# Four GNN layers on one core: edges dealt to the partitions in runs, layer 1's sums started beside the counting, records sent in a second part

## The chip, the core and the metric

The kernel runs on one core of a Trainium2 chip, in one launch. The metric is the device time in microseconds (us); shown is the median of three runs, and beside it one further execution that a hardware profiler recorded. Engines: PE (TensorE), DVE (VectorE), ACT (ScalarE), POOL (GpSimd), SP (SyncE). SP and ACT issue plain DMAs, POOL the indirect ones, with a list of rows.

## The reference, cut to what matters

A graph of 6250 nodes and 206250 edges, sorted by their target `dst`, goes through four layers, each of the form `x = x + layer(relu(layernorm(x)))`. What the change touches are the sums over edges of the first two layers:

```python
# layer 0: for every edge, a weight from the cosine of Wh[src] and Wh[dst],
# summed by src
Wr, Wc = Wh[row], Wh[col]                     # row = src, col = dst
prop = segment_sum((base * sim)[:, None] * Wc, row)
# layer 1: mean of the edges' own 64 features by dst, then a perceptron
sums = segment_sum(edge_attr_64, dst)
counts = segment_sum(ones(E), dst)
agg = sums / maximum(counts, 1)
```

Layers 2 and 3 sum or take a maximum by `src` as well, so the kernel sorts the edges by `src` once, in front of all layers.

## The kernel before, in words

Edges are worked in units of 512 (`UE`), four tiles (`T`) of 128 edges; 404 units hold all edges and some padding. Stages follow each other, each an own block with a barrier at its end:

`make_constants` loads x (`xs`), zeroes the eight tables `agg_part` and sets `same` to one, on SP's queue, and waits for all of it. `lay_edges` loads src, dst and two weights as rows of 512 edges, turns them with 16 rounds of transposes, so that one unit's edges lie over the 128 partitions, four neighbours in each, and stores them side by side in `KF` and `KB` (bfloat16 high and low part of each node number). `count_edges` makes for each unit two hot tests (DVE compares high and low part of src with a ramp, L331 and L333) and multiplies them on PE (L380) into the histogram of src; from it come each node's first position `start` and the tables `first`, `first_pair`, `last`.

`sort_and_aggregate` walks over the units a second time, in pairs, with two buffers of everything. For a unit, ACT copies its part of KF and KB (L496, L497, L502). PE spreads src and dst over the columns (L531, L539), DVE repeats the hot tests (L583, L585), makes `pick` (L588), `same` (which edges of a tile have the same dst, L593), finds for each edge how many before it in its tile share its dst (L598) or its src (L600), and from dst the `row` of a table (L611); an edge whose dst has come before in the tile goes to a spare row. PE looks the running histogram up tile by tile (L547), adds the tile to it (L549), ACT copies it (L507), and PE sums the features of equal dst (L555), copied by ACT to `sums` (L512). Then POOL issues eight indirect DMAs (L655, L658): for each tile one that adds 128 rows of 65 numbers into one of the eight tables of layer 1 (an "add"), and one that writes 128 records of 20 numbers to their sorted places (a "send"). POOL waits for an add into the same table from the pair before. SP loads features and, beside that, fills `src_rows` and `src_wide` with zeros, two DMAs of 384 KB together a unit (a "fill").

`layer0` then normalises x, projects it to `wh` (`project`, L717 and L728), makes the coefficients and writes two normed tables; `place_rows` scatters wh and marks with 104 indirect DMAs (L795, L798), `unpack_records` reads the records' two columns back (L854), and `layer0_edges` gathers rows for each edge (L1003). Later layers gather in the same way (L1484 in layer 2, L1933 in layer 3).

A helper `Steps` counts an engine's own instructions on a semaphore, and waits by it.

## Time and profile before

| | us |
|---|---|
| median of 3 runs | 13815.9 |
| lowest and highest run | 13810.68, 13832.82 |
| profiled execution, its own time | 13846.36 |
| its span | 13844.6 |

| engine | busy us, share of the span |
|---|---|
| PE | 7380.7, 53% |
| DVE | 6270.3, 45% |
| ACT | 2390.4, 17% |
| POOL | 9308.3, 67% |

The share of busy time is a mean over stages with different limits; what bounds a stage is read from that stage. The idle time of a group of instructions stands with what ended it. "issue" is idle time in which the engine waited for nothing that the profile shows. Times of a timeline count from the start of the span. PEclk is the clock granted to PE, as a share of 2.4 GHz.

### The profile page before, as it was taken

How to read it: one execution, taken by the hardware profiler on the slowest of the kernel's cores; microseconds unless marked ns; L12 is line 12 of the kernel's file. 1: busy time of each engine (PE TensorE's matmuls, PEld its weight loads, DVE VectorE, ACT ScalarE, POOL GpSimd, SP SyncE). 2: the span in 40 equal slices, each digit the busy share in tenths (PEclk: the TensorE clock that was granted, in tenths of full speed). 3: DMA queues.
4: the chain of work that ended last, by engine and by line, in shares of the span. 5: the costliest groups of instructions: out<-in, count | busy, mean ns of one | idle time of the engine just before them, and what ended most of it. 6: DMA issues, size and time to landing. Idle time of an engine off the chain costs nothing. (4 is left out here: it accounts for less than half of the span.)

```text
span 13844.6 us, 171907 instructions
## 1 busy us (share of the span) xinstructions
PE 7380.7 (53%) x38142; PEld 6048.6 (44%) x38142; DVE 6270.3 (45%) x18525; ACT 2390.4 (17%) x6618; POOL 9308.3 (67%) x8457
## 2 busy tenths in 40 slices
PE   3655555555555555336666644111112728888886
PEld 2444444444444444236666642111111425555553
DVE  5744444444444444225555542222223835555552
ACT  0011111111111111001111110000000614444442
POOL 0288888888888888457777751777775027777774
PEclk9999999999999999955565655555555959999996
DMA  1133333333333333243333321333333916666663
GB/s 57 22 58 57 59 57 59 57 59 57 58 58 57 59 57 59 32 108 99 99 100 99 101 65 61 93 92 91 93 92 104 314 51 174 177 181 174 179 177 81
DMA packets 1540429, 1290.96 MB, mean 93 GB/s; under 512 B 922639, under 2 KB 1117156, under 8 KB 1537966
## 3 DMA queue, kind: packets, MB, share of 16 engines
q1 hardware_dynamic: 943742, 728.42, 18.9%
q0 software_dynamic: 451200, 297.17, 15.7%
q10 hardware_dynamic: 145440, 264.83, 5.2%
q8 instruction: 20, 0.33, 0.0%
q14 instruction: 27, 0.22, 0.0%
HBM read 762.72 MB, written 526.79 MB: 93 GB/s over the span
## 5 line engine op out<-in xcount | busy, mean ns | idle before, releaser
L655 POOL DMA_INDIRECT agg_part<-sums,row x1616 | 2533.4, 1568 | 1078.3 <-ACT rec L502 586.5
L547 PE MATMUL picks<-hist_now,pick 104*128 104x64 f32 x3232 | 1091.5, 441 | 1994.0 <-ACT hist_now L507 1953.1
L1933 POOL DMA_INDIRECT l_q<-node_wide,l_idx x1616 | 1682.8, 1041 | 548.8 <-issue 459.7
L1003 POOL DMA_INDIRECT l_q<-normed_rows,l_idx x1616 | 1641.4, 1016 | 575.8 <-issue 492.1
L658 POOL DMA_INDIRECT records<-rec,place x1616 | 1577.7, 976 | 492.6 <-issue 492.6
L1484 POOL DMA_INDIRECT l_q<-node_rows,l_idx x1616 | 1524.7, 943 | 508.9 <-issue 492.2
L547 PEld LDWEIGHTS picks<-hist_now,pick 104*128 104x128 f32 x3232 | 829.4, 317 | 2180.9 <-ACT hist_now L507 2161.8
L1505 PE MATMUL l_qt<-ident,l_q 128*128 128x128 f32 x808 | 225.4, 435 | 1622.3 <-DMA l_q<-node_rows,l_idx 1622.3
L614 DVE CUSTOM_DVE_ANT_0 junk<-picks,shot_lo 128x64 f32<-128x64 f32 x1616 | 265.8, 221 | 1563.6 <-PE picks L547 1563.6
L1551 DVE TENSOR_TENSOR_SCAN l_a<-l_marks,l_a,l_vt 128x512 f32<-128x512 bf16 x202 | 258.5, 1280 | 1446.8 <-PE l_qt L1505 1446.8
L1505 PEld LDWEIGHTS l_qt<-ident,l_q 128*128 128x128 f32 x808 | 144.7, 217 | 1703.1 <-DMA l_q<-node_rows,l_idx 1703.1
L555 PE MATMUL total<-attr,same_dst 128*128 128x65 f32 x3232 | 787.4, 422 | 6.1 <-SPq L483 4.1
L2101 DVE TENSOR_TENSOR_SCAN l_seg<-l_marks,l_seg,l_msg 128x512 f32<-128x512 bf16 x404 | 519.5, 1286 | 568.2 <-ACT l_msg L2039 536.1
L555 PEld LDWEIGHTS total<-attr,same_dst 128*128 128x128 f32 x3232 | 736.7, 333 | 7.9 <-issue 7.1
L1022 PE MATMUL l_qt<-ident,l_q 128*128 128x128 f32 x808 | 225.0, 434 | 913.2 <-DMA l_q<-normed_rows,l_idx 913.2
L1969 PEld LDWEIGHTS l_pre<-ident,l_q 128*128 128x128 f32 x3232 | 406.6, 198 | 648.0 <-DMA l_q<-node_wide,l_idx 607.0
L1969 PE MATMUL l_pre<-ident,l_q 128*128 128x128 f32 x3232 | 486.6, 296 | 316.4 <-DMA l_q<-node_wide,l_idx 315.7
L600 DVE SCALAR_TENSOR_TENSOR junk<-src_row,kf,below 128x128 f32<-128x128 f32 x1616 | 558.6, 346 | 0.0
L583 DVE TENSOR_TENSOR shot_hi<-kb,count_hi 128x416 bf16<-128x416 bf16 x404 | 239.3, 592 | 695.7 <-ACT kf L497 695.7
L1022 PEld LDWEIGHTS l_qt<-ident,l_q 128*128 128x128 f32 x808 | 144.4, 215 | 930.5 <-DMA l_q<-normed_rows,l_idx 573.5
L502 ACT COPY rec<-kf 128x12 f32<-128x12 f32 x404 | 81.1, 201 | 2677.0 <-DMA records<-rec,place 2676.9
L507 ACT COPY hist_now<-hist 104x64 f32<-104x64 f32 x1616 | 342.7, 212 | 1060.4 <-PE hist L549 1060.4
(345 smaller groups left out, 17753.0 us busy)
## 6 DMA issues: line engine op xcount, KB each, us to landing
src_wide<-row_zeros SPq DMA_DIRECT2D x404, 256.0 KB
l_vr<-src_rows SPq DMA_DIRECT2D x404, 256.0 KB, 3.3
l_vr<-src_wide SPq DMA_DIRECT2D x404, 256.0 KB
seg_wide<-l_ob ACTq DMA_DIRECT2D x404, 256.0 KB
src_rows<-row_zeros SPq DMA_DIRECT2D x404, 128.0 KB
l_marks<-same_as_before SPq DMA_DIRECT2D x404, 128.0 KB, 3.1
seg_rows<-l_ob ACTq DMA_DIRECT2D x202, 256.0 KB, 2.1
u_dram<-l_u ACTq DMA_DIRECT2D x202, 256.0 KB, 2.8
```

Source lines behind the costliest of these rows:

```text
L547: t.matmul(picks[:, k * LO:(k + 1) * LO], pick[s][:, k * P:(k + 1) * P], table[k % 2][:, :], start=True, stop=True).then_inc(S["picked"], 1)
L555: mm = t.matmul(total[:, k * (D + 1):(k + 1) * (D + 1)], same[:, k, :], attr[s][:, k, :], start=True, stop=True)
L600: last = v.scalar_tensor_tensor(junk_rank[:, k, :], src_row[:, k * P:(k + 1) * P], kf[s][:, k, 0:1], c.below[:, :], ALU.is_equal, ALU.mult ...
L655: nc.gpsimd.indirect_dma_start(c.agg_parts[n], bass.IndirectOffsetOnAxis(row[s][:, k:k + 1], 0), sums[s][:, k, :], None, compute_op=ALU.ad ...
L658: nc.gpsimd.indirect_dma_start(c.records, bass.IndirectOffsetOnAxis(place[s][:, k:k + 1], 0), rec[s][:, k, :], None).then_inc(S[f"rec_out{ ...
L1003: nc.gpsimd.indirect_dma_start(q[g.s][:, k, h * (D + 1):(h + 1) * (D + 1)], None, c.normed_rows[h], bass.IndirectOffsetOnAxis(idx[g.s // 2 ...
L1022: t.transpose(by_tile(qt[g.s2][:, :])[:, k, :], q[g.s][:, k, 1:1 + 2 * D], c.ident[:, :])
L1484: nc.gpsimd.indirect_dma_start(q[g.s][:, k, h * D:(h + 1) * D], None, c.node_rows, bass.IndirectOffsetOnAxis(idx[g.s // 2][:, h, g.s2 * T ...
L1505: mm = t.transpose(by_tile(qt[g.s][:, :])[:, k, :], q[g.s][:, k, :], c.ident[:, :])
L1933: nc.gpsimd.indirect_dma_start(q[g.s][:, k, :], None, c.node_wide, bass.IndirectOffsetOnAxis(idx[g.s // 2][:, g.s2 * T + k:g.s2 * T + k + ...
L1969: mm = t.matmul(by_tile(pre[g.s2][:, :])[:, k, :], q[g.s][:, k, :], c.ident[:, :], start=False, stop=True, skip_group_check=True)
L2101: v.tensor_tensor_scan(seg[g.s2][:, :], marks[g.s][:, :], msg[g.s2][:, :], seg[1 - g.s2][:, UE - 1:UE], ALU.mult, ALU.add).then_inc(S["seg ...
```

## The change

Edges are dealt to the partitions in runs: partition p holds edges 1611 p to 1611 p + 1610, and the 42 left over stand in a last column. So the loads are plain rows, no transposes are needed, a tile is one column of 128 edges from distant parts of the list, and there are 403 units. KF and KB hold each field by itself. The edge loads go out on ACT's queue ahead of the zeroing of the tables, and only POOL's first add waits for the latter. The node work of layer 0 moves to the front (`layer0_nodes`, the old lines up to the normed tables).

The sort becomes two parts. `count_and_aggregate` counts all 403 units and does the adds of 269 of them (`AU`: units 0 to 267 and the last), with eight tables and four buffers; one round of its loops is four units of adds and six of counting, and SP's fills are all in here. `place_edges` sends the records of all 403 units with three buffers (for a unit, `ready` makes the hot tests, the pick and the ranks, `settle` the place), and does the adds of the other 134 (`AG`), one after every three units, with four tables and one buffer. In the lookups, the tile's count now comes ahead of the pick. `place_and_unpack` has the scatters and the unpacking in one block.

A cut of the diff, most removed lines left out since they stand above (`At(q, s, m)` stands for number m q + s, `late(d)` for "not among the first d"):

```diff
+ROWS = E // P
+LASTP = E - P * ROWS
+CT = ROWS + 1
+SU = CT // T
+AG = SU // 3
+AU = 2 * AG + 1
+AQ = AG // 2
...
+            nc.vector.memset(c.raw_i[0][:, ROWS:CT], N)
+            nc.vector.memset(c.raw_i[1][:, ROWS:CT], N)
+            nc.vector.memset(c.raw_w[0][:, ROWS:CT], 0.0)
+            st.done(nc.vector.memset(c.raw_w[1][:, ROWS:CT], 0.0))
+            st.done(nc.vector.memset(c.units[:, :], 1.0))
+            st.done(nc.vector.memset(c.zeros[:, :], 0.0))
...
+        @block.scalar
+        def _(act):
+            act.wait_ge(step, 2)
+            for source, place in zip((c.src, c.dst, c.edge_weight, c.edge_weight_n2), c.raw_i + c.raw_w):
+                act.dma_start(place[:, 0:ROWS], source[0:P * ROWS].rearrange("(p r) -> p r", p=P))\
+                   .then_inc(c.edges_in, 16)
+                act.dma_start(place[0:LASTP, ROWS:CT], source[P * ROWS:E].rearrange("(p r) -> p r", r=1))\
+                   .then_inc(c.edges_in, 16)
+            act.wait_ge(step, 4)
             for t in range(TABLES):
-                sp.dma_start(c.agg_parts[t].rearrange("(p r) d -> p (r d)", p=P), zeros[:, :]).then_inc(filled, 16)
-            sp.wait_ge(filled, 16 * (TABLES + 1))
+                act.dma_start(c.agg_parts[t].rearrange("(p r) d -> p (r d)", p=P), c.zeros[:, :])\
+                   .then_inc(c.tables_zero, 16)
+            act.dma_start(c.same[0:EP, :].rearrange("(p r) o -> p (r o)", p=P), c.units[:, :])\
+               .then_inc(c.tables_zero, 16)
...
+def rows_of_unit(table, u, full=T):
+    return table[0:P * ROWS, :].rearrange("(p r) d -> p r d", p=P)[:, bass.ds(u * T, full), :]
...
+        attr, sums = (many_of(4, n, [P, T, D + 1]) for n in ("attr", "sums"))
+        kb = many_of(2, "kb", [P, 2, T], BF16)
+        hot_lo, hot_hi = many_of(3, "hot_lo", [P, T, LO], BF16), many_of(3, "hot_hi", [P, T, HI], BF16)
...
+        def landed(eng, g, ago):
+            for k in range(T):
+                eng.wait_ge(tables_out[T * (g.s % 2) + k], 16 * (2 * g.q + g.s // 2 + 1 - ago // 2))
...
+            def body(i):
+                for s in range(4):
+                    load(At(i, s, 4))
+                    fill(At(i, s, 6).n)
...
+            def give(g):
+                act.wait_ge(S["summed"], g.n + 1)
+                if g.late(4):
+                    landed(act, g, 4)
+                a.copy(sums[g.s][:, :, :], total[g.s % 2][:, 0:T * (D + 1)].rearrange("p (k d) -> p k d", k=T))\
+                    .then_inc(S["sums_copied"], 1)
...
+            def unit(g):
+                st = Steps(dve, S["step"], PER * g.n)
+                dst = KF[:, 2, tiles(unit_of(g))]
+                dve.wait_ge(S["dst_up"], g.n + 1)
+                if g.late(2):
+                    dve.wait_ge(S["summed"], g.n - 1)
+                v.tensor_tensor(same[g.s % 2][:, :, :], dst_row[g.s % 2][:, :].rearrange("p (k e) -> p k e", k=T),
+                                spread(dst, P), ALU.is_equal).then_inc(S["same_made"], 1)
+                dve.wait_ge(S["same_made"], g.n + 1)
+                for k in range(T):
+                    last = v.tensor_tensor_reduce(junk[:, k, :], same[g.s % 2][:, k, :], c.below[:, :], 1.0, 0.0, ALU.mult,
+                                                  ALU.add, dup[:, k:k + 1])
+                last.then_inc(S["dup_made"], 1)
+                st.run(v.tensor_tensor(t0[:, :], c.spare_row[:, :], dst, ALU.subtract))
+                dve.wait_ge(S["dup_made"], g.n + 1)
+                st.run(v.scalar_tensor_tensor(t0[:, :], dup[:, :], 0.0, t0[:, :], ALU.is_gt, ALU.mult))
+                if g.late(4):
+                    landed(dve, g, 4)
+                v.tensor_tensor(row[g.s][:, :], t0[:, :], dst, ALU.add).then_inc(S["row_made"], 1)
...
+            def hots(m):
+                if m.late(3):
+                    dve.wait_ge(S["counted"], m.n - 2)
+                v.tensor_tensor(hot_hi[m.s % 3][:, :, :], spread(KB[:, 0, tiles(m.n)], HI),
+                                spread_mid(c.count_hi[:, :], T), ALU.is_equal)
+                v.tensor_tensor(hot_lo[m.s % 3][:, :, :], spread(KB[:, 1, tiles(m.n)], LO),
+                                spread_mid(c.count_lo[:, :], T), ALU.is_equal).then_inc(S["hots_made"], 1)
+            def body(i):
+                for s in range(4):
+                    unit(At(i, s, 4))
+                    hots(At(i, s, 6))
...
+            def unit(g):
+                pool.wait_ge(S["sums_copied"], g.n + 1)
+                pool.wait_ge(S["row_made"], g.n + 1)
+                if g.late(2):
+                    landed(pool, g, 2)
+                waited(pool, S["pool_waited"])
+                for k in range(T):
+                    n = T * (g.s % 2) + k
+                    nc.gpsimd.indirect_dma_start(
+                        c.agg_parts[n], bass.IndirectOffsetOnAxis(row[g.s][:, k:k + 1], 0), sums[g.s][:, k, :],
+                        None, compute_op=ALU.add).then_inc(tables_out[n], 16)
...
+def place_edges(c, KF, KB, start):
...
+            def body(i):
+                for s in range(3):
+                    r = At(i, s, 3)
+                    if r.late(3):
+                        sp.wait_ge(S[f"rec_out{s}"], 64 * i)
+                    waited(sp, S["sync_waited"])
+                    sp.dma_start(rec[s][:, :, 0:DE], rows_of_unit(c.edge_attr_16, r.n)).then_inc(S[f"rec_in{s}"], 16)
+                if used(i):
+                    sp.wait_ge(S["summed"], i)
+                else:
+                    sp.wait_ge(S["begun"], 1)
                 waited(sp, S["sync_waited"])
+                sp.dma_start(attr[:, :, 0:D], rows_of_unit(c.edge_attr_64, i + (AU - 1))).then_inc(S["attr_in"], 16)
...
+            def tables(r):
+                for k in range(T):
+                    act.wait_ge(S["added"], T * r.n + k + 2)
+                    if k or r.late(1):
+                        act.wait_ge(S["picked"], T * r.n + k)
+                    a.copy(table[(k + 1) % 2][:, :], hist[0:HI, 0:LO]).then_inc(S["hist_copied"], 1)
...
+            def look_up(r):
+                pe.wait_ge(S["pick_made"], r.n + 1)
+                if r.late(1):
+                    pe.wait_ge(S["picks_read"], r.n)
+                for k in range(T):
+                    pe.wait_ge(S["hist_copied"], T * r.n + k + 1)
+                    t.matmul(h, hot_hi[r.s][:, k, :], hot_lo[r.s][:, k, :], start=False, stop=True,
+                             skip_group_check=True).then_inc(S["added"], 1)
+                    t.matmul(picks[:, k * LO:(k + 1) * LO], pick[r.s][:, k * P:(k + 1) * P],
+                             table[k % 2][:, :], start=True, stop=True).then_inc(S["picked"], 1)
...
+            def body(i):
+                for s in range(3):
+                    r = At(i, s, 3)
+                    spread_rows(r + 1)
+                    if s == 0:
+                        spread_dst(i)
+                    look_up(r)
+                    if s == 2:
+                        sum_up(i)
...
+            def settle(r):
+                dve.wait_ge(S["picked"], T * (r.n + 1))
+                for k in range(T):
+                    last = v.tensor_tensor_reduce(junk_pick[:, k, 0:LO], picks[:, k * LO:(k + 1) * LO],
+                                                  hot_lo[r.s][:, k, :], 1.0, 0.0, ALU.mult, ALU.add,
+                                                  base[r.s][:, k:k + 1])
+                last.then_inc(S["picks_read"], 1)
+                dve.wait_ge(S["picks_read"], r.n + 1)
+                dve.wait_ge(S["rows_read"], r.n + 1)
+                if r.late(3):
+                    dve.wait_ge(S[f"rec_out{r.s}"], 64 * r.q)
+                v.tensor_tensor(place[r.s][:, :], rank[r.s][:, :], base[r.s][:, :], ALU.add)\
...
+            def body(i):
+                for s in range(3):
+                    r = At(i, s, 3)
+                    ready(r + 1)
+                    settle(r)
+                    if s == 1:
+                        unit(i)
...
+                pool.wait_ge(S["place_made"], r.n + 1)
+                pool.wait_ge(S["rec_filled"], r.n + 1)
+                pool.wait_ge(S[f"rec_in{r.s}"], 16 * (r.q + 1) + (16 if isinstance(r.q, int) and r.n == SU - 1 else 0))
+                waited(pool, S["pool_waited"])
+                for k in range(T):
+                    nc.gpsimd.indirect_dma_start(
+                        c.records, bass.IndirectOffsetOnAxis(place[r.s][:, k:k + 1], 0), rec[r.s][:, k, :],
+                        None).then_inc(S[f"rec_out{r.s}"], 16)
...
+            def add(i):
+                pool.wait_ge(S["sums_copied"], i + 1)
+                pool.wait_ge(S["row_made"], i + 1)
+                if used(i):
                     for k in range(T):
+                        pool.wait_ge(tables_out[k], before + 16 * i)
+                waited(pool, S["pool_waited"])
+                for k in range(T):
+                    nc.gpsimd.indirect_dma_start(
+                        c.agg_parts[k], bass.IndirectOffsetOnAxis(row[:, k:k + 1], 0), sums[:, k, :],
+                        None, compute_op=ALU.add).then_inc(tables_out[k], 16)
...
+            def body(i):
+                for s in range(3):
+                    send(At(i, s, 3))
+                add(i)
...
+def place_and_unpack(c, rows, marks, coupling):
...
+            sp.wait_ge(mids, 2)
+            sp.wait_ge(c.spot_sem, c.spotted)
+            sp.dma_start(c.src_rows[1:2, :], mid[:, :]).then_inc(put, 16)
+            sp.wait_ge(put, 16)
...
+                    make_constants(c)
+                    with own_semaphores(c):
+                        layer0_nodes(c, nodes, ins[7], ins[8], ins[10], ins[11])
+                        lay_edges(c, KF, KB)
+                with own_semaphores(c):
+                    count_and_aggregate(c, KF, KB, start)
+                with own_semaphores(c):
+                    place_edges(c, KF, KB, start)
             with own_semaphores(c):
-                lay_edges(c, KF, KB)
-                count_edges(c, KB, start)
-            with own_semaphores(c):
-                sort_and_aggregate(c, KF, KB, start)
-        with own_semaphores(c):
-            layer0(c, ins[7], ins[8], ins[10], ins[11])
+                layer0(c, nodes)
```

## Rows read from the trace of the kernel before

**Rows 1.** The page, section 2: POOL's busy tenths in 40 equal slices.

```profile
POOL 0288888888888888457777751777775027777774
```

**Rows 2.** Groups by line, whole span: count, busy us, mean ns, idle us before, releaser.

```profile
L655 POOL DMA_INDIRECT agg_part<-sums,row x1616 | 2533.4, 1568 | 1078.3 <-ACT rec L502 586.5 <-issue 491.8
...
L1003 POOL DMA_INDIRECT l_q<-normed_rows,l_idx x1616 | 1641.4, 1016 | 575.8 <-issue 492.1 <-ACT l_idx L1080 83.6
L658 POOL DMA_INDIRECT records<-rec,place x1616 | 1577.7, 976 | 492.6 <-issue 492.6
L1484 POOL DMA_INDIRECT l_q<-node_rows,l_idx x1616 | 1524.7, 943 | 508.9 <-issue 492.2 <-ACT l_idx L1513 16.7
```

**Rows 3.** Timeline of one unit, 2990 to 3003: start us, us, engine, idle before.

```profile
2990.03 1.56 POOL L655 DMA_INDIRECT agg_part<-sums,row  x1 [0.30 <-issue]
...
2990.56 0.59 DVE L583 TENSOR_TENSOR shot_hi<-kb,count_hi 128x416 bf16<-128x416 bf16 x1 [1.61 <-ACT kf L497]
...
2991.83 1.06 PE L539 MATMUL dst_row<-identb,kb 128*128 128x128 bf16 x8
2991.90 0.98 POOL L658 DMA_INDIRECT records<-rec,place  x1 [0.30 <-issue]
...
2993.18 1.57 POOL L655 DMA_INDIRECT agg_part<-sums,row  x1 [0.30 <-issue]
...
2996.50 0.17 DVE L611 TENSOR_TENSOR row<-srt,kf 128x4 int32<-128x4 f32 x1 [0.43 <-DMA agg_part<-sums,row]
...
2998.82 0.69 PE L547 MATMUL picks<-hist_now,pick 104*128 104x64 f32 x2 [0.37 <-ACT hist_now L507]
...
2999.87 0.69 PE L547 MATMUL picks<-hist_now,pick 104*128 104x64 f32 x2 [0.30 <-ACT hist_now L507]
...
3000.44 1.94 PE L555 MATMUL total<-attr,same_dst 128*128 128x65 f32 x8
```

**Rows 4.** Stretches: length, busy us of each engine, PEclk, DMA share, GB/s.

```profile
0.00:56.00 56.00, 0.00 (x0) 0.00 (x0) 8.46 (x14) 0.41 (x1) 1.90 (x13) 1.00 0.77 295
56.00:162.00 106.00, 0.00 (x0) 0.00 (x0) 1.71 (x4) 0.88 (x1) 0.00 (x0) 1.00 0.09 31
...
208.00:549.00 341.00, 224.87 (x1616) 170.68 (x1617) 340.70 (x808) 0.00 (x0) 0.00 (x0) 1.00 0.00 0
...
574.00:5685.00 5111.00, 2737.39 (x16117) 2474.32 (x16115) 2276.84 (x12900) 662.91 (x3221) 4111.11 (x3232) 1.00 0.36 58
```

**Rows 5.** Timeline, 5810 to 6030: first and last of 104 scatters, unpacking, first gather.

```profile
5813.71 0.96 POOL L795 DMA_INDIRECT src_rows<-l0n_wh,first_pair  x1 [128.92 <-ACTq L770]
...
5943.71 0.95 POOL L798 DMA_INDIRECT same_as_before<-l0n_zero,first  x1 [0.30 <-issue]
...
5954.86 51.02 SPq L854 DMA_DIRECT2D unpack<-records  x4
...
6028.28 0.98 POOL L1003 DMA_INDIRECT l_q<-normed_rows,l_idx  x1 [83.62 <-ACT l_idx L1080]
```

**Rows 6.** Timeline of the layout, 180 to 200.

```profile
185.18 3.04 DVE L292 TENSOR_TENSOR KB<-KF,lay_i 128x1616 bf16<-128x1616 f32 x1
...
194.90 1.84 DVE L294 SCALAR_TENSOR_TENSOR lay_z<-lay_z,lay_a 128x1616 f32<-128x1616 f32 x1
```

**Rows 7.** Line 655: from issue to landing.

```profile
DMA to landing us min/median/max: 3.0/3.2/4.6
```

**Rows 8.** Timeline, 606 to 610, DVE and POOL.

```profile
607.82 0.59 DVE L583 TENSOR_TENSOR shot_hi<-kb,count_hi 128x416 bf16<-128x416 bf16 x1 [2.97 <-ACT kf L497]
...
607.89 1.37 POOL L658 DMA_INDIRECT records<-rec,place  x1 [0.30 <-issue]
```

**Rows 9.** Line 717, its matmuls in layers 0 and 2: ns min/median/max, first and last start.

```profile
L717 PE MATMUL pj_up<-ident,l0n_h x52: 392/421/422, 5719.0 to 5752.3; 128*64 128x128 f32 x52
...
L717 PE MATMUL pj_up<-ident,l2n_h x52: 393/421/422, 8517.6 to 8552.0; 128*64 128x128 f32 x52
```

**Rows 10.** Stretch 8500 to 8560, columns as in rows 4.

```profile
8500.00:8560.00 60.00, 41.33 (x183) 33.01 (x184) 14.28 (x22) 7.51 (x13) 1.82 (x2) 0.50 0.05 11
```

More of the change, by code:

```diff
@@ L369, in _ @@
[L369 to L387 removed]
+            st.run(v.tensor_tensor(n0[:, :], n0[:, :], c.has[:, :], ALU.mult))
@@ new lines, in _, with body @@
+            stage(at(1, 3))
+            fill(at(0, 3))
+            def body(i, last=False):
+                stage_dst(i)
+                for s in range(3):
+                    r = At(i, s, 3)
+                    if not (last and s == 2):
+                        stage(r + 2)
+                    tables(r)
+                    fill(r + 1)
+                    if s == 2:
+                        give(i)
+            body(0)
+            with act.Fori(1, AG - 1) as i:
+                body(i)
@@ L517, in _ @@
+            body(AG - 1, last=True)
+            tables(at(SU - 1, 3))
         @block.tensor
@@ L575, in _ @@
[L575 to L592 removed]
+            PER = 2
@@ L621, in unit @@
+                v.tensor_tensor(row[:, :], t0[:, :], dst, ALU.add).then_inc(S["row_made"], 1)
                 assert st.n == PER
[L623 to L635 removed]
```

797 lines of the change are left out of this document (417 added, 380 removed).

## The prediction

> **What bounds the kernel now.** I read the slices of the page first: POOL is busy in eight tenths of every slice from the third to the sixteenth, and in three later stretches [rows 1]. What it does there is in the groups of instructions: 1616 adds into the tables of layer 1 and 1616 sends of records, and the idle time before them is almost all "issue", 0.30 us between two of POOL's own instructions [rows 2]. The one real wait, 586.5 us, is the start. The timeline of a unit in the middle has add and send in turn without a hole [rows 3]: (2533.4 + 491.8 + 1577.7 + 492.6) / 404 = 12.61 us a unit, 5096 us in all. An add is 3025.2 / 1616 = 1.872 us, a send 2070.3 / 1616 = 1.281 us, gaps included. PE is busy 54% of that stage and DVE 45% [rows 4], so the stage is POOL's.
>
> Then the stretches in which POOL has nothing to do [rows 4, 5]: 0 to 574, where the tables are zeroed (to 56), the edges loaded (to 162, with DMA at 0.09 of its capacity), laid out (to 208) and counted (to 549, DVE busy throughout); 5685 to 5814, the nodes of layer 0; and after 104 scatters (131 us) the unpacking, 5945 to 6028 [rows 5]. The first gather of layer 0 starts at 6028.28; behind it nothing is changed, so the sum is made up to there.
>
> **The change part by part.**
>
> *Number of POOL instructions.* 403 units in place of 404: 1612 x 1.872 + 1612 x 1.281 = 5083 us, 13 less. No add becomes cheaper: a tile still needs 128 rows sent. All gain has to come from POOL's empty stretches.
>
> *Start.* The xs memset is now first, edge loads go out on ACT's queue before the zeroing, and only POOL's first add waits for the tables. xs and edges are 1.6 + 3.3 MB; at the 295 GB/s of the first stretch [rows 4] 17 us, so the first block ends at about 24. The node stage follows: 129 us of idle POOL before its first scatter, of which I take 9 for the landing and the change of block (10.2 at 5944.7), all from [rows 5], so 120; 7 more because its weights load beside the zeroing: 151. The layout took 46, a good third of it 16 rounds of transposes that are gone; DVE now works on unit stride, where three operands took 1.84 us against 3.04 with a stride of 4 [rows 6]. I take 21, and 3 for a load and the block: 175. Then 14 for a change of block and the first unit, out of the 25 that stood between 549 and 574 with the histogram's tail in them: 189. Bounds: 170, if blocks follow without loss, and 235, if xs gets through only when the zeroing is done (56 before). Before: 574.
>
> *First part, 269 units of adds only.* POOL 4 x 1.872 = 7.49 us a unit, 2014 us. Under it must fit: on PE the spreading of dst (1.06), the sums (1.94) [rows 3] and 1.5 units of counting (224.87 / 404 = 0.56 each [rows 4]), 3.8 us; on DVE at most all its work of an old unit, 2276.84 / 404 = 5.6, and half a pair of hot tests more (0.84 a pair [rows 4]), 6.1 us. So counting costs nothing, covered by POOL; uncovered it is the 341 us of before. SP adds 1.5 fills a unit: 0.72 MB in 7.49 us, 97 GB/s against 295 seen. An add waits for that of two units before: issued at 5.6 us of its unit, it may take 9.4 us from issue; it takes 3.2, at most 4.6 [rows 7]. Four buffers of sums let DVE and ACT run three units ahead. Ends at 2203.
>
> *Between the parts.* The histogram's tail, 10 us of small steps, runs while POOL is on its last units, since DVE is ahead. POOL waits for the last landing (3.2 - 1.6), the end of the block with its semaphores (8) and the first place, which needs hot tests, two spreads and four lookups (12): 22, so 2225. Bounds 15 and 40.
>
> *Second part, 134 rounds of three sends and one add.* POOL 12 x 1.281 + 4 x 1.872 = 22.86 us a round, with the last unit 3069 us: 5294. PE in a round: three times 0.5 + 1.06 + 4 x 1.05 (the step from tile to tile in the lookups of before [rows 3]), and 1.06 and 1.94 once: 20.3. That is an upper bound, since the table's copy no longer waits behind the pick. DVE at most 3 x 5.6 = 17. The add has one buffer only: its landing comes 1.6 us after POOL has gone on to three sends (15.4 us), and DVE, which waits for it with row, has after the first two sends' places are made still 8.6 us for the third, of which it needs about 5; ready of the next unit and ACT's copies stand behind that wait, with a round's time. Nothing shows, but PE has only 10% in hand.
>
> *After it.* 9 us to the next block: 5303. 104 scatters, 131 us: 5434. Unpacking (73 us) now runs beside them on SP and DVE and costs nothing; uncovered it is 73. From the last scatter to the first gather 10.2 as now [rows 5] and 1.4 for staging: 5446. Before 6028. So far 582 us less.
>
> *What is given back.* DVE and POOL disturb each other. A send that began at 607.89, 0.07 us into a hot test, took 1.37 us in place of 0.98 [rows 8]: held to 0.13 us before the test's end. The gathers of layer 0 average 1016 ns against 943 in layer 2, whose DVE does less beside them [rows 2]. In the sort of before it hardly ever hits, because DVE keeps a fixed rhythm with POOL: its hot test begins 0.5 us after an add has begun [rows 3]. The new order shifts this. In the first part DVE is released by a landing, 3.3 us after the start of a unit's last add [rows 3], that is 1.45 us into POOL's next unit; row takes 0.2, and the hot test of 0.59 stands at 1.6 to 2.2, while POOL's second add starts at 1.87: a hit of about 0.2 us, and in the fourth unit, with three pairs of tests, two. 5 x 0.2 x 67 = 67 us. In the second part I see no such lock; at a random phase a test of 0.59 and one of 0.42 cost 0.075 + 0.029 us at a mean distance of 1.43 us ((d - 0.13)^2 / 2 over the distance), x 403 = 42, and the short reductions 11. Together 120. Bounds: nothing, as before, and 806 x 0.39 = 314, every test a hit.
>
> The Trainium skill, "SBUF — State Buffer", section "Who interferes with whom", says that a DVE instruction with two SBUF inputs contends with GpSimd's reads, and that the later of the two is blocked until the other ends. By that rule an overlap costs the whole rest of the DVE instruction, about 0.1 us more than the row shows, some 60 us more in all; the trace agrees that it happens, and shows that it spares the sort of before.
>
> **The sum.** 189 + 2014 + 22 + 3069 + 9 + 131 + 12 = 5446; with 120 given back 5566 against 6028, 462 less. Against the profiled execution's own time, 13846.4 (span 13844.6 and 1.8 around it), 13384. That execution is 30 us, 0.2%, above the median of the runs shown; I take most of this off: 13360. A difference of 0.2%, 28 us, is about what a measurement here can tell from none.
>
> **TensorE's clock** is no term. The column says 1.00 in the sort [rows 4], but the same transposes of line 717 take 421 ns after it, at 5719, and at 8517, where the stretch is granted 0.50 [rows 9, 10]. So the PE durations above are already those of the lower level, 1.2 GHz, and can only become shorter.
>
> **The rivals.**
> 1. *The rhythm stays clear* (15%): no test meets a start of POOL. For it: 1616 sends of before have a mean of 976 ns. Against it: the hot tests are now 1.5 a unit, at a place worked out to hit. Time 13360 - 120 = 13240. At the other end, with every test a hit (3%), 13550.
> 2. *The second part is bound by the lookup chain* (8%): PE's 20.3 us and four or five handoffs between PE, ACT and DVE that nothing hides. Each us over 22.86 a round costs 134; at 24.7 a round 250: 13610. For it: PE stands waiting for ACT in each tile of the lookups [rows 3]; against it: PE's bound is made with that step in it.
> 3. *The adds land late* (3%), and this ends slower. Before, a tile of 128 neighbours in sorted order had few different targets, and most rows went to adjacent spare rows; now all 128 go to distant rows, with more fill traffic beside them. From 9.4 us of landing on POOL waits; each further us costs 134. It decides against the change from 9.4 + 462 / 134 = 12.8 us, four times the 3.2 of now; at 15 it is 14110. Against it: of 1616 landings none is above 4.6 [rows 7].
> 4. *The start gains less* (5%): edges or xs wait behind the zeroing and the first add comes at 235 or later, and the gap is 40: 13425 and up.
> 5. *The counting is not hidden* (2%): it outlasts the adds. At 341 us against 2014 this can hardly be; 13700.
>
> My case, 64%: 13360, its own range 13300 to 13440. Range for 8 in 10: from rival 1's 13240, less a little for a faster layout, 13225, to 13500, which takes in rival 4 and part of the strong hits; beyond are rivals 2, 3 and 5. Faster by over 0.2%: all but rival 3 and a little, 0.95; same 0.01; slower 0.04.
>
> **What would show it.** First add near 189; 7.5 to 7.8 us a unit with "issue" alone before the adds, some of which take 1.7 to 1.9 us where a hot test runs; the last add of the first part near 2270; a round of 23 to 23.3 us; unpacking inside the scatters; first gather near 5566. Wrong would be: POOL waiting for tables, place or sums; a landing above 9; a round above 24 us; or adds that keep 1.57 throughout.

## The result: faster by 4.25%, and 116 us below the forecast time

The changed kernel takes 13244.2 us in the median of 4 runs (13197.7 to 13248.5), the kernel before 13820.9 in the same company (13810.7 to 13832.8): ratio 0.9575, 95% interval 0.9556 to 0.9594. Forecast was 13360 with a range from 13225 to 13500; the time lies in that range, near its low end, but below the 13300 to 13440 of "my case". It stands where rival 1 stood (13240), although rival 1 is not what happened.

The page of the changed kernel, section 2, POOL's busy tenths, which answer to [rows 1]. POOL now works from the first slice, without the hole before layer 0.

```profile
POOL 3888887777777777777777607777772137777773
```

Groups by line: count, busy us, mean ns, idle us before and its releaser. They answer to [rows 2]; L583 are the adds of the first part, L875 and L887 sends and adds of the second, L1266 and L1762 the gathers of layers 0 and 2.

```profile
L583 POOL DMA_INDIRECT agg_part<-ag_sums,ag_row x1076 | 1716.2, 1595 | 506.1 <-issue 324.7 <-ACT ag_sums L412 178.9 <-DMA agg_part<-ag_sums,ag_row 2.1
L1266 POOL DMA_INDIRECT l_q<-normed_rows,l_idx x1616 | 1597.0, 988 | 503.4 <-issue 492.2 <-ACT l_idx L1343 11.2
L875 POOL DMA_INDIRECT records<-pl_rec,pl_place x1612 | 1578.7, 979 | 506.0 <-issue 411.5 <-ACT pl_rec L673 50.3 <-DVE pl_place L827 44.2
L1762 POOL DMA_INDIRECT l_q<-node_rows,l_idx x1616 | 1524.9, 944 | 508.5 <-issue 492.2 <-ACT l_idx L1791 16.3
L887 POOL DMA_INDIRECT agg_part<-pl_sums,pl_row x536 | 840.8, 1569 | 163.4 <-issue 123.4 <-DVE pl_place L827 39.9
```

Two things are to be read here. First, the wait of 586.5 us for the start has become 178.9, and little has taken its place: 2.1 us for landings (7 gaps of the usual 0.30), 11.2 ahead of layer 0, and 15.0 us between the two parts, which stand in the 44.2 on L875. The rest of those 44.2 and all of the 50.3 are 96 and 165 gaps of 0.30 us each, as long as the gap called "issue"; a send that had really waited would show more. Second, the durations moved: adds went from 1568 to 1595 ns in the first part, sends from 976 to 979, and the gathers of layer 0 the other way, from 1016 to 988.

Stretches of the changed kernel, columns as in [rows 4]: constants, nodes of layer 0, layout, first part, the gap, second part, the scatters. The zeroing of the tables and the edge loads run on beside the nodes.

```profile
0.00:25.00 25.00, 0.00 (x0) 0.00 (x0) 8.26 (x17) 0.00 (x0) 1.91 (x13) 1.00 0.79 253
25.00:155.00 130.00, 37.24 (x156) 30.17 (x156) 33.05 (x32) 17.11 (x25) 0.00 (x0) 1.00 0.65 131
155.00:174.00 19.00, 0.00 (x0) 0.00 (x0) 18.64 (x14) 7.30 (x5) 0.00 (x0) 1.00 0.00 0
181.00:2225.00 2044.00, 918.66 (x5887) 843.48 (x5884) 882.97 (x4034) 126.54 (x534) 1716.20 (x1076) 1.00 0.61 112
2225.00:2240.00 15.00, 8.68 (x63) 7.98 (x63) 7.21 (x35) 2.00 (x13) 0.03 (x2) 1.00 0.15 18
2240.00:5314.00 3074.00, 1947.28 (x11757) 1760.52 (x11756) 1656.96 (x9635) 569.83 (x2674) 2419.46 (x2148) 0.50 0.20 21
5323.00:5455.00 132.00, 7.93 (x99) 7.74 (x96) 4.56 (x11) 0.00 (x0) 100.21 (x104) 0.53 0.60 139
```

The end of the sort, timeline; [rows 5] has the same places before. The scatters begin 8.96 us after the last send, the records are unpacked from 5322.22 on beside them, and the first gather of layer 0 follows the last scatter by 11.23 us, where it waited 83.62.

```profile
5312.94 0.95 POOL L875 DMA_INDIRECT records<-pl_rec,pl_place  x1 [0.30 <-issue]
...
5322.22 0.85 SPq L1095 DMA_DIRECT2D unpack<-records  x1
5322.85 0.96 POOL L1105 DMA_INDIRECT src_rows<-l0n_wh,first_pair  x1 [8.96 <-ACTq L1084]
...
5453.66 0.96 POOL L1107 DMA_INDIRECT same_as_before<-l0n_zero,first  x1 [0.30 <-issue]
...
5465.85 0.98 POOL L1266 DMA_INDIRECT l_q<-normed_rows,l_idx  x1 [11.23 <-ACT l_idx L1343]
```

The forecast of the profiled execution was 13384; it took 13248.5, 135.5 less. By the steps of the sum (us):

```
step                              forecast   measured   difference
start, to the first add              189       181.1       -7.9
first part (2014 + 67 given back)   2081      2044.0      -37.0
between the parts                     22        15.0       -7.0
second part (3069 + 53)             3122      3073.9      -48.1
to the first scatter                   9         9.0        0.0
104 scatters                         131       131.8       +0.8
to the first gather of layer 0        12        11.2       -0.8
sum: first gather at                5566      5465.8     -100.2
gathers of layer 0                2133.5      2089.2      -44.3
all behind them                                            +9.0
```

The first gather of layer 0 comes 562.4 us earlier than before (5465.85 against 6028.28). The first add gains 393.1 us (574.13 to 181.06), and the wait ahead of the scatters 120.0 (128.92 to 8.96). The wait behind them gains 72.4 (83.62 to 11.23). The two parts together take 22.2 us more than the one sort of before (5132.8 against 5110.7), and the scatters 0.8 more.

### The profile page after: what moved, and what is told of

It reads as the page before. It is cut to its first block and busy times, and to the rows that moved or that the text cites. A ratio compares the mean times of both kernels' runs of the same rounds, so it can differ in the third digit from the quotient of the medians.

```text
span 13246.8 us, 175748 instructions
## 1 busy us (share of the span) xinstructions
PE 7272.4 (55%) x38034; PEld 5998.3 (45%) x38034; DVE 6171.1 (47%) x18466; ACT 2427.1 (18%) x6611; POOL 9299.0 (70%) x8449
## 5 line engine op out<-in xcount | busy, mean ns | idle before, releaser
L583 POOL DMA_INDIRECT agg_part<-ag_sums,ag_row x1076 | 1716.2, 1595 | 506.1 <-issue 324.7
L1266 POOL DMA_INDIRECT l_q<-normed_rows,l_idx x1616 | 1597.0, 988 | 503.4 <-issue 492.2
L875 POOL DMA_INDIRECT records<-pl_rec,pl_place x1612 | 1578.7, 979 | 506.0 <-issue 411.5
L1762 POOL DMA_INDIRECT l_q<-node_rows,l_idx x1616 | 1524.9, 944 | 508.5 <-issue 492.2
L752 PE MATMUL pl_picks<-pl_table,pl_pick 104*128 104x64 f32 x3224 | 1028.5, 438 | 0.0
L887 POOL DMA_INDIRECT agg_part<-pl_sums,pl_row x536 | 840.8, 1569 | 163.4 <-issue 123.4
L752 PEld LDWEIGHTS pl_picks<-pl_table,pl_pick 104*128 104x128 f32 x3224 | 878.5, 333 | 0.0
L460 PE MATMUL ag_hist<-ag_hot_lo,ag_hot_hi 128*104 128x64 bf16 x1612 | 223.2, 279 | 1096.1 <-DVE ag_hot_lo L520 1096.1
L460 PEld LDWEIGHTS ag_hist<-ag_hot_lo,ag_hot_hi 128*104 128x104 bf16 x1612 | 169.9, 194 | 1163.8 <-DVE ag_hot_lo L520 1163.8
L732 PE MATMUL pl_hi_row<-identb,pl_kb 128*128 128x128 bf16 x1612 | 251.8, 312 | 615.9 <-DVE pl_pick L806 615.4
L512 DVE TENSOR_TENSOR ag_row<-ag_t,KF 128x4 int32<-128x4 f32 x269 | 44.0, 163 | 1110.5 <-DMA agg_part<-ag_sums,ag_row 1110.3
L750 PE MATMUL pl_hist<-pl_hot_lo,pl_hot_hi 128*104 128x64 bf16 x1612 | 460.5, 286 | 135.0 <-ACT pl_table L682 128.0
L453 PE MATMUL ag_total<-ag_attr,ag_same 128*128 128x65 f32 x2152 | 515.0, 418 | 0.6 <-DMA ag_attr<-in_edge_attr_dram 0.6
```

The source lines that it names most:

```text
L453: mm = t.matmul(total[g.s % 2][:, k * (D + 1):(k + 1) * (D + 1)], same[g.s % 2][:, k, :], attr[g.s][:, k, :], start=True, stop=True)
L460: mm = t.matmul(h, hot_hi[m.s % 3][:, k, :], hot_lo[m.s % 3][:, k, :], start=False, stop=True, skip_group_check=True)
L583: nc.gpsimd.indirect_dma_start(c.agg_parts[n], bass.IndirectOffsetOnAxis(row[g.s][:, k:k + 1], 0), sums[g.s][:, k, :], None, compute_op=AL ...
L750: t.matmul(h, hot_hi[r.s][:, k, :], hot_lo[r.s][:, k, :], start=False, stop=True, skip_group_check=True).then_inc(S["added"], 1)
L752: t.matmul(picks[:, k * LO:(k + 1) * LO], pick[r.s][:, k * P:(k + 1) * P], table[k % 2][:, :], start=True, stop=True).then_inc(S["picked"], 1)
L875: nc.gpsimd.indirect_dma_start(c.records, bass.IndirectOffsetOnAxis(place[r.s][:, k:k + 1], 0), rec[r.s][:, k, :], None).then_inc(S[f"rec_ ...
```

## The experiments

"Changed kernel" is the changed kernel's first profile, unless said otherwise. All ratios are to the kernel before, run on the same chip in the same group of runs.

**How far one execution is from the next.** The changed kernel a second time:

> The changed kernel itself, in the company of the variants: 13245 us within 0.2%, and in the profile the same places as before: first add of layer 1 at 181, end of the first part 2225, second part 3074 us, first gather of layer 0 near 5466. Rival: places drift by tens of us between executions, and then no variant of under 0.5% can be read from a profile.

13275.8 us, ratio 0.9603 (0.9582 to 0.9623). First add at 181.9, first part 2052.1, gap 15.0, second part 3076.1, layer 0's gathers 2118.8, where the first profile had 2089.2. So between these two profiles the stages of the sort differ by up to 8 us, and layer 0's by 30. The kernel before a second time:

> The kernel before once more with a profile, to see what of the 44 us that layer 0's gathers lost (2133.5 us before, 2089 to 2119 in eleven executions of the new order) belongs to the kernel. Theory A (the phase in which DVE meets POOL there differs from execution to execution): here also a value between 2090 and 2135, not 2133 again. Rival B (it is a property of the kernel before): 2130 to 2137. The sort of layer 1 stays at 5110 us, since it was held nowhere.

Ratio to itself 1.0005 (0.9990 to 1.0021). Sort 5110.2 us (5110.7 in the first profile), layer 0's gathers 2135.2 (2133.5). That is rival B's number. In the twelve other executions with a profile, all of the new order, layer 0's gathers took 2089 to 2119. Two profiles of the old order against twelve of the new (mean 2106) speak for 28 us that belong to the new order and not to the execution. Which of its differences brings them, no run shows.

**Counting set apart.** DVE makes all hot tests ahead of the first unit of adds, and PE all counts. `tests(i)` are the six pairs of tests of a round.

```diff
                 for s in range(4):
                     unit(At(i, s, 4))
-                    hots(At(i, s, 6))
-                for s in range(4, 6):
-                    hots(At(i, s, 6))
...
+            tests(0)
+            with dve.Fori(1, AQ) as i:
+                tests(i)
+            hots(at(SU - 1, 6))
             body(0)
             with dve.Fori(1, AQ) as i:
                 body(i)
```

> All counting is done ahead of the first add, in the same block; the first part then has adds alone. Theory A (counting costs nothing under the adds but the stretch it gives them): first add at 181 + 341 = 522, first part from 2044 to about 2006 us because no test meets a start, kernel 303 us longer, plus or minus 45 for layer 0's own phase. Rival B (counting under the adds costs POOL nothing at all): 341 longer. Rival C (counting holds up DVE beside the adds): first part well under 2000.

13579.5 us, ratio 0.9814 (0.9796 to 0.9831). First add at 518.3, first part 2005.9 us with a mean of 1560 ns. Theory A holds: the counting was hidden. It costs 337 us where nothing covers it; under the adds it costs the 38 us by which it stretches the first part (46 by the second profile).

**Four tables in place of eight.**

```diff
-                if g.late(2):
-                    landed(pool, g, 2)
+                if g.late(1):
+                    for k in range(T):
+                        pool.wait_ge(tables_out[k], 16 * g.n)
...
-                    n = T * (g.s % 2) + k
+                    n = k
```

> First part with four tables of sums in place of eight (all units add into tables 0 to 3, each waits for the landing of the unit before). Theory A (the landing, 3.0 to 3.3 us from issue, reaches 1.45 us beyond the end of the last add and the gap): 1.45 to 1.6 us more a unit, 390 to 430 us in the first part, all of it as POOL waiting for a landing. Rival B (the landing falls mostly under the waits that are there anyway): under 100 us.

13988.6 us, ratio 1.0104 (1.0084 to 1.0123): this one edit turns the gain into a loss. The first part takes 2758.5 us, 2.66 us more a unit, where 1.45 to 1.6 were expected. The timeline shows where the rest is; L584 are the adds, L512 is row, which DVE makes when the same four adds have landed:

```profile
1487.87 0.16 DVE L512 TENSOR_TENSOR ag_row<-ag_t,KF 128x4 int32<-128x4 f32 x1 [6.71 <-DMA agg_part<-ag_sums,ag_row]
...
1488.63 1.75 POOL L584 DMA_INDIRECT agg_part<-ag_sums,ag_row  x1 [2.60 <-DMA agg_part<-ag_sums,ag_row]
...
1494.40 1.56 POOL L584 DMA_INDIRECT agg_part<-ag_sums,ag_row  x1 [0.30 <-issue]
...
1498.94 0.16 DVE L512 TENSOR_TENSOR ag_row<-ag_t,KF 128x4 int32<-128x4 f32 x1 [8.07 <-DMA agg_part<-ag_sums,ag_row]
...
1499.72 1.73 POOL L584 DMA_INDIRECT agg_part<-ag_sums,ag_row  x1 [3.76 <-DMA agg_part<-ag_sums,ag_row]
```

DVE goes on 4.54 us after the issue of the unit's last add (1494.40), in the unit before 3.4 us after it (that add began 4.15 us before 1488.63), and POOL 0.77 us later than DVE. So the expectation went wrong in two places. It took the typical landing, 3.0 to 3.3 us, for all, where only about half of the units get it, and it had nothing for the time from DVE's start to POOL's: (3.4 + 4.54) / 2 + 0.77 - 1.86 = 2.9 for these two units (1.86 is an add with its gap, which the landing covers). Over the whole part POOL waits 780.6 us for landings, 260 times.

**Unpacking after the scatters.**

```diff
         def _(sp):
+            sp.wait_ge(c.spot_sem, c.spotted)
             for n in range(4):
```

> The four loads that unpack the records wait for all 104 scatters. Theory A (unpacking was hidden entirely): last scatter to first gather from 11 us to about 84, kernel 73 us longer. Rival B (the loads were slowed by the scatters, or ended after them, so little was hidden): clearly less than 73.

13338.5 us, ratio 0.9638 (0.9614 to 0.9662). The first gather comes 75.0 us after the last scatter:

```profile
5464.21 51.51 SPq L1096 DMA_DIRECT2D unpack<-records  x4
...
5537.94 0.98 POOL L1267 DMA_INDIRECT l_q<-normed_rows,l_idx  x1 [75.01 <-ACT l_idx L1344]
```

That is 63.8 more than 11.2. Theory A holds, with the smaller number: of the 83.6 us before, 9 were a change of block that this variant doesn't have. The whole kernel shows it too: 62.7 us more than the changed kernel in the same group (13275.8).

**Zeroing first.** The edges are queued behind the zeroing of the tables, and xs waits for it.

```diff
-            sp.wait_ge(step, 1)
+            sp.wait_ge(step, 4)
+            sp.wait_ge(c.tables_zero, 16 * (TABLES + 2))
```

> The tables are zeroed first, xs waits for that and the edges are queued behind it. Theory A (the node stage starts when xs is in, and the first add 156 us later): node stage from 25 to about 60, first add from 181 to about 216, kernel 35 us longer. Rival B (POOL's first add waits for the tables in any case): first add stays at 181.

13294.1 us, ratio 0.9595 (0.9569 to 0.9620). First add at 211.7, 30.6 later: theory A, with the smaller number. The order of the loads is worth 31 us of the first term. The ratio of the whole kernel can't show it: it lies between the two of the changed kernel (0.9575 and 0.9603).

**Adds to adjacent rows.**

```diff
-                v.tensor_tensor(row[g.s][:, :], t0[:, :], dst, ALU.add).then_inc(S["row_made"], 1)
+                v.tensor_copy(row[g.s][:, :], c.spare_row[:, :]).then_inc(S["row_made"], 1)
```

> Leaves out the true target rows of the adds of the first part: every add goes to the 128 adjacent spare rows of its table, the others of the reference's sums are missing there. Theory A (distance of rows doesn't matter to these adds): landing 3.0 to 3.3 us, mean duration 1.59, first part 2044 us. Rival B (rows far apart land later): landing well below 3.0 here, and rival 3 of the prediction was near. Rival C (many adds to the same rows in a row collide): landing above 4 us.

So this kernel leaves out part of layer 1's sums, and serves for its times alone. 13275.8 us, ratio 0.9595 (0.9577 to 0.9613), first part 2049.3 us, mean 1600 ns, landing 3.0/3.4/6.0 us where the second profile of the changed kernel has 3.0/3.3/6.4. The distance between rows doesn't matter here, so of rival 3's two reasons the first had no ground. The second, the fills, delays some landings, as shown further on, but no landing took more than 6.4 us in the two profiles of the changed kernel, and rival 3 needed more than 9.4.

**Tests moved away from the place worked out.** `between` makes one pair of hot tests behind `same`, and `behind` a second pair in every second unit.

```diff
+                if between:
+                    between()
                 dve.wait_ge(S["same_made"], g.n + 1)
...
                 last.then_inc(S["dup_made"], 1)
+                if behind:
+                    behind()
```

> First part only: the hot tests of the counting move on DVE from behind row (where the second add of POOL starts) to behind same and behind the duplicate sums, one or two pairs a unit. Theory A (an add that starts while a test with two SBUF inputs runs is held until near the test's end): hardly any add above 1.65 us, mean from 1595 to about 1560 ns, first part 2044 us to about 2007, whole kernel 35 us less (0.3%). Rival B (the long adds come from the DMA traffic or from the landings beside them): mean and first part stay, 1595 and 2044.

13259.7 us, ratio 0.9585 (0.9563 to 0.9608); first part 2045.5 us, mean 1597 ns: nothing gained, by the numbers that rival B gave. But the long adds only stood elsewhere. Each add was paired with what DVE was doing when it began: 262 adds began during a test (mean 1716 ns), against 205 in the changed kernel (1746); the 609 that began while DVE did nothing took 1555. So the theory that a test holds an add's start stands so far, and what failed is the place: DVE's release isn't at one phase. In the changed kernel row starts 3.3 us after the last add that it waits for in units 0 and 2 of four, and 4.2 us in units 1 and 3. Only the former put the first test on POOL's second add. In the lines below, L512 is row, L518 and L520 are the two hot tests:

```profile
1201.31 1.56 POOL L583 DMA_INDIRECT agg_part<-ag_sums,ag_row  x1 [0.30 <-issue]
...
1201.78 0.16 DVE L512 TENSOR_TENSOR ag_row<-ag_t,KF 128x4 int32<-128x4 f32 x1 [5.63 <-DMA agg_part<-ag_sums,ag_row]
1202.01 0.59 DVE L518 TENSOR_TENSOR ag_hot_hi<-KB,count_hi 128x416 bf16<-128x416 bf16 x1
...
1202.52 0.42 DVE L520 TENSOR_TENSOR ag_hot_lo<-KB,count_lo 128x256 bf16<-128x256 bf16 x1
...
1203.17 1.55 POOL L583 DMA_INDIRECT agg_part<-ag_sums,ag_row  x1 [0.30 <-issue]
...
1206.89 1.55 POOL L583 DMA_INDIRECT agg_part<-ag_sums,ag_row  x1 [0.30 <-issue]
...
1208.32 0.16 DVE L512 TENSOR_TENSOR ag_row<-ag_t,KF 128x4 int32<-128x4 f32 x1 [3.54 <-DMA agg_part<-ag_sums,ag_row]
1208.48 0.59 DVE L518 TENSOR_TENSOR ag_hot_hi<-KB,count_hi 128x416 bf16<-128x416 bf16 x1
...
1208.74 1.76 POOL L583 DMA_INDIRECT agg_part<-ag_sums,ag_row  x1 [0.30 <-issue]
```

The unit that begins at 1199.46 meets the late release: the tests run from 2.55 to 3.48 us of it, between the starts of POOL's second and third add. The next, from 1206.89, meets the early one, and its second add takes 1.76.

**The fills out of the first part.** SP sends the fills of zeros in the second part, three a round:

```diff
                 for s in range(4):
                     load(At(i, s, 4))
-                    fill(At(i, s, 6).n)
-                for s in range(4, 6):
-                    fill(At(i, s, 6).n)
...
                     r = At(i, s, 3)
+                    fill(r.n)
```

> The fills of zeros that SP sends in the first part go out in the second part. In the changed kernel DVE's row starts 3.3 us after the last add it waits for in every second unit and 4.2 in the others, and the long adds stand in the second place of the units with 3.3. Theory A (the late release comes from the fills in the queues): all units at 3.3, long adds in the second place of every unit, first part about 30 us longer (2044 to some 2075). Rival B (the late release belongs to tables 4 to 7, which the late units wait for): the pattern and the 2044 to 2052 stay. In the second part, with fills beside: sends stay at 958 if their length before (977) came from the order alone.

13296.1 us, ratio 0.9613 (0.9598 to 0.9628). Row now starts 3.3 to 3.4 us after its add in all four units, the second adds take 1765 to 1805 ns in the mean in all four, and the first part takes 2077.4 us, 33 more (25 by the second profile): theory A. So the fills beside the adds delay every second release, and this kept half of the collisions away. Why every second one and not each, no run shows. Sends keep a median of 958 ns with the fills beside them, so their 977 before [rows 2] are not from traffic.

**Adds and sends in turn.** `add` now has the waits alone, and `send(..., True)` issues one add behind each of its four sends.

```diff
-                for s in range(3):
+                for s in range(2):
                     send(At(i, s, 3))
                 add(i)
+                send(At(i, 2, 3), True)
```

> Second part only: in each round of three sends and one add, POOL takes the four adds in turn with the four sends of the last unit, in place of four adds in a row. Theory A (a send right behind an add costs POOL more by itself, 977 to 991 ns against 958, and an add behind a send 10 to 50 ns more than one behind an add): the four sends in turn show 977 to 991, the four adds 1565 to 1607, second part 8 to 33 us longer. Rival B (the sends of before were longer because of the fills beside them, the order has no part in it): all sends 958, second part within 5 us.

13271.0 us, ratio 0.9603 (0.9582 to 0.9624). Second part 3105.4 us, 31.5 longer (29.2 than in the second profile), and a send behind an add has a median of 977 ns, as before the change. That is theory A's number, but only some 3 us of it are the order's own for the sends: in the changed kernel the first three sends behind the adds of a round take 991, 974 and 961 ns, 52 above three times 958, and here four take 977, 76 above. The rest is 133 sends held by the duplicate sums (1075 ns) and more by the tests: this order too has moved DVE's work onto POOL's starts. What it does show is what the order of the change gains: 1612 sends at 958 in place of 977 are 31 us, less 134 times 52 ns behind the adds, 24 in all. One thing warns against reading such small differences from one build to another: the adds of the first part, which this edit leaves alone, take 1542 or 1543 ns undisturbed here, and 1547 or 1560 in the changed kernel. No run explains it. The 977 and 958 of the sends stand in one build.

**The tests in PSUM.** If the hold comes from DVE's second SBUF input, it must go when that input lies elsewhere. `cmp` is a PSUM bank:

```diff
+            v.tensor_copy(cmp[:, 0:HI], c.count_hi[:, :])
+            v.tensor_copy(cmp[:, HI:HI + LO], c.count_lo[:, :])
...
-                                spread_mid(c.count_hi[:, :], T), ALU.is_equal)
+                                spread_mid(cmp[:, 0:HI], T), ALU.is_equal)
```

> The rows of numbers with which the hot tests compare lie in PSUM in both parts, so that a test has one SBUF input in place of two; nothing else is changed. Theory A (POOL's start is held by DVE's second SBUF input, as no add was held by same, which reads PSUM): no held adds, first part from 2044 or 2052 to about 2006 us, as when the counting stood apart; the 241 held sends of the second part fall from 1075 to 958 ns, second part 28 us less; together about 70 us less, 0.5%. Rival B (any long DVE instruction holds POOL, or the DMA traffic does): both parts stay.

13192.0 us, ratio 0.9539 (0.9523 to 0.9554), the first variant that is faster than the changed kernel (by its two ratios, 50 to 89 us). First part 2008.3 us (36 or 44 less), second 3045.3 (28.6 or 30.8 less). The tests meet POOL as often as ever (197 adds), and no longer cost anything; this pair stands as close as the one shown above with 1.76:

```profile
1205.85 0.59 DVE L522 TENSOR_TENSOR ag_hot_hi<-KB,ag_cmp 128x416 bf16<-128x416 f32 x1
...
1206.01 1.56 POOL L587 DMA_INDIRECT agg_part<-ag_sums,ag_row  x1 [0.30 <-issue]
```

170 adds began during the first test of a pair and took 1557 ns in the mean; 234 sends began during the second and took 957, against 1075 in the changed kernel. One thing changed beside the place: `cmp` is f32 where the rows in SBUF were bf16. The next run has no such change.

**The last layer's messages too.** There the segment scan reads marks and messages, both from SBUF. `msg` moves to PSUM, f32 as before:

```diff
-                if g.late(2):
-                    act.wait_ge(S["seg_made"], g.n - 1)
-                a_.activation(msg[g.s2][:, :], my[:, :], ACT.Silu, bias=b2).then_inc(S["msg_made"], 1)
+                if g.late(1):
+                    act.wait_ge(S["seg_made"], g.n)
+                a_.activation(msg[:, :], my[:, :], ACT.Silu, bias=b2).then_inc(S["msg_made"], 1)
```

> As the tests in PSUM, and in the last layer the messages that the segment scan reads lie in PSUM too, in one buffer in place of two in SBUF. Theory A (390 gathers of the last layer start during that scan and take 1372 ns in place of 944, 167 us in all): the last layer's gathers from 2185 us to about 2020, the kernel 230 us less than the changed one, near 13015. Rival B (one buffer of messages puts ACT behind DVE's scan, and the layer becomes bound by that chain): less than 100 us of it, or slower.

13036.7 us, ratio 0.9426 (0.9413 to 0.9439). The gathers of the last layer, first in the changed kernel, then here (ns min/median/max):

```profile
L2211 POOL DMA_INDIRECT l_q<-node_wide,l_idx x1616: 940/944/1936, 10832.0 to 13015.9; - x180
```

```profile
L2218 POOL DMA_INDIRECT l_q<-node_wide,l_idx x1616: 940/944/972, 10783.6 to 12800.1; - x180
```

From 2184 us to 2017 between first and last start, 167 less: what the 390 gathers that began during the scan had been worth (1372 ns in place of 944). The kernel's median falls by 155 against the run before. A twin in the changed kernel says the same: 405 gathers of this layer began during another scan of that shape (L2365), which already reads PSUM, and took 943. The one buffer of messages in place of two shows no cost. This version beats both kernels: 1.6% under the changed one (13244.2).

## Why the prediction held, and where it was off

**The number.** The own range of "my case" was missed: its mechanism came, its amount given back did not. That the time fell where rival 1 stood is luck. Rival 1 let nothing be held; the runs show 64 to 75 us held in the sort. What brought the time down to its place beside that are a faster start, sends that are shorter in a row, and a layer 0 that no term had.

**Start, 189 against 181.1.** The layout ends at 173.9, forecast 175. The rest is the first unit with its block: 7 us, where 14 were allowed.

**Counting hidden, eight tables, unpacking hidden:** right, each shown by taking the cover away (337, 714 and 64 us). The change of block ahead of the scatters came as forecast (9.0), and the node stage took 130 us at the front where 127 were allowed; for these two, and for the layout in runs, there is the trace and no run of their own. The prediction let POOL wait for a landing only from 9.4 us on, and it never did. With four tables the wait for it costs more than the whole gain; the slack of two units is what carries the first part.

**What is given back: this is the mis-sized term.** Of the 120 us, 67 and 53, the runs show 36 to 44 in the first part (2044.0 and 2052.1 against 2008.3 with the tests in PSUM) and 29 to 31 in the second. In the first part mechanism and place were right for every second unit: 205 collisions where five in four units would be 336. What failed is "DVE is released by a landing, 3.3 us after the start of a unit's last add": with the fills beside, that is so in half of the units, and 4.2 in the others. In the second part the step "I see no such lock; at a random phase" failed: the second send of the second unit of a round is held in 132 of 134 rounds (median 1169 ns), so there is a lock. It costs less than the 42 + 11 us reckoned for random meetings, 29.

**The second part's own rate** was 24 us too high (3069 against 3045.3 with nothing held). I took the 976 ns of a send from a kernel in which every send follows an add; in a row of twelve it takes 958. Rival 2, the lookup chain, did not show: within the second part no gap of POOL is above 0.31 us.

**Layer 0** was no term, since nothing in it changed. It gave 28 us in the mean (44 in the profiled execution), because DVE's scan holds POOL's gathers less there: in the changed kernel 170 of them begin during the scan and take 1119 ns, before 194 with 1329. Above the 944 of an undisturbed gather that is 30 us against 75, the whole 44. Why the phase is another one stays open. And layer 0 still has a hold that no run removed: 197 gathers begin during the sum of L1447, which has two SBUF inputs, and take 1157 ns.

**The rule that was weighed** (the Trainium skill, "SBUF — State Buffer", section "Who interferes with whom"): that two SBUF inputs make the difference is borne out, by the tests and the messages in PSUM, and by same, which reads PSUM. That the later one waits to the very end would have made the forecast worse still; the 192 adds that began during the longer test did so 321 ns before its end in the mean, and took 190 more than the 1560 of an undisturbed one, that is to 0.13 us before its end, as [rows 8] had it.

**TensorE's clock** was no term, and rightly. The groups of lines 443, in the first part at a granted clock of 1.00, and 732, in the second at 0.50, are the same kind of matmul:

```profile
L443 PE MATMUL ag_dst_row<-identb,ag_kb 128*128 128x128 bf16 x2132 | 275.5, 310 | 3.3 <-ACT ag_kb L406 0.7
```

```profile
L732 PE MATMUL pl_hi_row<-identb,pl_kb 128*128 128x128 bf16 x1600 | 249.9, 312 | 615.4 <-DVE pl_pick L806 615.4
```

310 and 312 ns: the matmuls of the first part already take what they take where the lower level, 1.2 GHz, is granted. Nor does the kernel's time follow the clock: its four runs have a mean granted clock of 0.70, 0.81, 0.70 and 0.70, and the one with 0.81 took 13243.1 us, next to the median.

## What to carry to other kernels

When one engine only issues transfers and a stage is bound by it, look for time where it has nothing to do. Then check each piece of work that is to be hidden by a run in which nothing hides it. Where DVE runs beside indirect transfers of POOL, move one of DVE's two SBUF inputs to PSUM before tuning phases. Phases move with every edit, here with the change itself, the moved tests, the moved fills and the adds in turn. The operand's place ended the matter for 64 to 75 us in the sort and 167 in the last layer, and nothing got slower by it. A landing's median hides which of its users get the late half. And a buffer's slack should be priced with the time that POOL takes to start behind it, 0.77 us here, not by the landing alone.

## What the runs showed of the hardware beyond the forecast

- An indirect transfer's cost on POOL depends on the one ahead of it. Sends take 958 ns in a row, 991, 974 and 961 behind adds in a row, and 977 in turn with adds; the first add behind twelve sends takes 1607, then 1562, 1554 and 1549.
- Zero fills of 384 KB a unit on SP's queue put 0.8 us on the landing of POOL's adds in every second unit (the last add of the unit 4.1 us, 3.2 with the fills elsewhere), while the median of all stays the same within 0.1.
- POOL starts 0.76 us in the median after DVE on the landings of the same adds (0.78 in the mean, 261 units with four tables). A step of the program's own stands ahead of that add on POOL, and no run sets it apart.
- Whether 128 accumulated rows are adjacent or spread over a table changed neither their duration on POOL (1600 against 1603 ns) nor their landing (3.4 and 3.3 us).
